# Layer norm scale and shift on the transposed side of the projections, and a buffer cleared in 13 transfers

**Trace summary.** One profiled execution on the slowest core, in us unless ns is written; L12 is line 12 of the kernel. 1 busy time (PEld: TensorE's weight loads), 2 busy tenths in 40 slices (PEclk: granted clock), 3 DMA queues, 4 the chain that ended last, 5 costly groups with the idle time before them and its releaser, 6 DMA issues. The chain is left out here.

```text
span 1852.0 us, 28114 instructions
## 1 busy us (share of the span) xinstructions
PE 1591.8 (86%) x10250; PEld 942.5 (51%) x10251; DVE 932.9 (50%) x1064; ACT 821.5 (44%) x1543; POOL 462.5 (25%) x303
## 2 busy tenths in 40 slices
PE   6786739999999999999927099999999999999970
PEld 3565413333333333333315077777777777777740
DVE  5664728999999999999485011111111111111107
ACT  3231328888888888888913011212121212121112
POOL 0132101141111111111160670633606060600015
PEclk9898869999999999999957599999999999999995
DMA  6151774333333333330040561332404040400028
GB/s 217 63 119 57 100 280 75 41 42 41 51 51 53 49 42 41 41 41 3 3 182 0 191 206 67 126 119 74 164 28 164 28 164 28 164 28 29 22 74 306
DMA packets 68081, 165.48 MB, mean 89 GB/s; under 512 B 9954, under 2 KB 12306, under 8 KB 66456
## 3 DMA queue, kind: packets, MB, share of 16 engines
q1 hardware_dynamic: 51640, 127.03, 27.0%
q10 hardware_dynamic: 11232, 20.45, 3.2%
q0 software_dynamic: 5120, 16.78, 2.5%
HBM read 115.43 MB, written 47.72 MB: 88 GB/s over the span
## 5 line engine op out<-in xcount | busy, mean ns | idle before, releaser
L687 DVE TENSOR_REDUCE arena<-psum 128x1 f32<-128x1024 f32 x512 | 624.3, 1221 | 96.7 <-PE psum L823 91.8
L568 ACT ACTIVATE arena<-psum 128x512 f32<-128x512 f32 x1024 | 555.7, 597 | 125.3 <-PE psum L889 107.1
L1354 PE MATMUL psum<-w_parts,xT_parts 128*128 x1872 | 449.7, 396 | 2.9 <-DVE xT_parts L1484 1.7
L1354 PEld LDWEIGHTS psum<-w_parts,xT_parts 128*128 128x128 f32 x1872 | 347.6, 189 | 74.5 <-issue 3.5
L905 PE MATMUL psum<-arena 128*32 128x256 f32 x4096 | 329.8, 394 | 8.9 <-ACT arena L539 8.3
L889 PE MATMUL psum<-stack_q,stack_k 50*128 50x512 f32 x1024 | 269.6, 502 | 31.7 <-DMA stack_q<-shift_low 31.4
L823 PE MATMUL psum<-stack_k,stack_q 48*128 48x512 f32 x1024 | 218.4, 408 | 22.2 <-DVE arena L687 20.5
L889 PEld LDWEIGHTS psum<-stack_q,stack_k 50*128 50x128 f32 x1024 | 105.6, 185 | 246.7 <-ACT arena L568 194.3
L1497 DVE TENSOR_TENSOR hidden<-hidden,psum 128x512 f32<-128x512 f32 x78 | 53.6, 687 | 336.0 <-PE psum L1354 336.0
L1261 POOL TENSOR_TENSOR w_parts<-w_raw,w_parts 128x4096 fp32r<-128x4096 f32 (+1 forms) x24 | 181.0, 7542 | 3.8 <-issue 0.6
L905 PEld LDWEIGHTS psum<-arena 128*32 128x32 f32 x4096 | 82.3, 108 | 183.8 <-issue 123.6
(11 more groups left out here) (152 smaller groups left out, 1170.9 us busy)
## 6 DMA issues: line engine op xcount, KB each, us to landing
w_raw<-in_w SPq DMA_DIRECT2D x16, 2048.0 KB, 8.1
stack_q<-q_parts SPq DMA_DIRECT2D x96, 256.0 KB
slots_x<-arena SPq DMA_DIRECT2D x1, 9984.0 KB, 43.6
x_rows<-slots_x ACTq DMA_DIRECT2D x39, 256.0 KB, 2.7
slots_y<-y_rows ACTq DMA_DIRECT2D x39, 256.0 KB, 2.0
w_raw<-in_wo SPq DMA_DIRECT2D x8, 1024.0 KB, 5.6
wo_half<-in_wo SPq DMA_DIRECT2D x8, 1024.0 KB, 5.1
arena<-in_wmod SPq DMA_DIRECT2D x6, 1024.0 KB, 14.8
```

Of the source, the lines that this page charges most:

```text
L568: nc.scalar.activation(probs[s % 2][:, half, h, :], unit_bank(unit), ACT.Exp, scale=DH ** -0.5).then_inc(unit_free, 1)
L687: nc.vector.tensor_reduce(peaks[:, g % 2, column:column + 1], slots[slot_of(p)].rearrange("p b n -> p (b n)"), AX, ALU.max, negate=True).t ...
L1354: last = nc.tensor.matmul(ps, xT[:, u, x_part, k, :], parts[:, buffer, at:at + CHUNK], start=k + p == 0, stop=k == KD - 1 and p == 2)
```

**Timings so far.**

| | before |
|---|---|
| median of 3 executions | 1854.19 us (1853.07 to 1859.24) |
| the profiled execution | 1853.84 us |
| its span | 1852.0 us |
| granted TensorE clock, mean | 0.929 |
| PE busy | 1591.8 us (86%) |
| DVE (VectorE) busy | 932.9 us (50%) |
| ACT (ScalarE) busy | 821.5 us (44%) |
| first projection matmul starts | 35.15 us |
| PE busy between 240 and 260 us | 0.00 us |
| clock between 240 and 260, 260 and 280 us | 0.51, 0.63 |
| clearing of `slots_x`: one transfer | 9984.0 KB, 43.6 us from issue to landing |

**Reference program.**

```python
mod = (silu(c) @ wmod).reshape(2, 6, 1, 512)
sa, ca, ga, sb, cb, gb = (mod[:, n] for n in range(6))
ga = (2 * (ga >= 0) - 1) * maximum(abs(ga), 0.25)      # gb likewise
h = layernorm(x) * (1 + ca) + sa
q, k, v = h @ Wq.T, h @ Wk.T, h @ Wv.T
probs = softmax(scores(q, k) / 4)                      # per head
a_mem = elu(q) @ memory / (elu(q) @ memory_norm)
x = x + ga * ((probs @ v) * (1 - w) + a_mem * w)       # w = sigmoid(memory_weight)
h = layernorm(x) * (1 + cb) + sb
x = x + gb * routed_moe(h)                             # top 2 of 8, gated silu
```

**Patch.** In the first stage VectorE now only subtracts the mean and divides by the deviation (one operation for a tile). Turning goes by slice of 128 features of a whole quarter, with two PSUM banks in turn. The scale (1 + ca) is now a column and is applied by the copy out of PSUM and by the operation that finds the low part. The shift is multiplied by the weights once (`project_shift`), and the result is added as a bias when a block leaves PSUM. The modulation rows come from matmuls with 2 columns instead of a broadcast operand of 128, and the gates reach all partitions through DRAM. The peaks are spread otherwise over the blocks, and the first of a block is taken ahead of the other work. The `slots_x` buffer is cleared by 13 transfers, one in each of the first 13 groups, and behind the group's second `load_shift`; the third stack and the later modulation weights are also loaded behind the first of these.

```diff
-IN_FIRST_STAGE = 16
+IN_FIRST_STAGE = 15
...
-    if j == 2 and n >= 2:
-        return [n - 2]
+    if j == 2 and n >= 4:
+        return [0] if n == 4 else [1, 2]
     if j == 3:
-        return [4 + 2 * n, 5 + 2 * n]
+        return [3 + 2 * n, 4 + 2 * n]
     return []
...
+            sp.dma_start(m.consts[:, :], dram.consts).then_inc(consts_loaded, 16)
             sp.dma_start(m.x[:, 0:4, :], xs[:, 0:4, :]).then_inc(x_loaded[0], 16)
-            sp.dma_start(m.consts[:, :], dram.consts).then_inc(consts_loaded, 16)
...
+            def spread_gates():
+
+                sp.wait_ge(gates_found, 1)
+                for n, of in enumerate((rows_a, gate_rest)):
+                    sp.dma_start(dram.gates_a[n], of[64:64 + BATCH, :]).then_inc(gates_stored, 16)
+                sp.wait_ge(gates_stored, 32)
+                for n, to in enumerate((gate_mem, m.gate_att[:, :, :])):
+                    sp.dma_start(to, dram.gates_a[n].partition_broadcast(P)).then_inc(gates_spread, 16)
+
+            def clear_slots(g):
+
+                rows = dram.slots_x.rearrange("(r p) d -> p r d", p=P)[:, 3 * g:3 * g + 3, :]
+                sp.dma_start(rows, zeros[:, None, :].to_broadcast([P, 3, D])).then_inc(slots_zeroed, 16)
...
             load_shift(0, 0)
-            load_stacks(2)
             sp.wait_ge(mem_added, TILES)
             sp.wait_ge(v_kept, QUARTERS)
-            for t in range(3):
-                sp.dma_start(wmod_b[:, t], wm[3 + t]).then_inc(wmod_b_loaded, 16)
             sp.wait_ge(zeros_set, 1)
-            sp.dma_start(dram.slots_x.rearrange("(r p) d -> p r d", p=P),
-                         zeros[:, None, :].to_broadcast([P, SLOT_TILES, D])).then_inc(slots_zeroed, 16)
             for g in range(GROUPS):
                 if g and g + 2 < GROUPS:
                     sp.wait_ge(unit_full, scores_until(STEPS * g - 1))
                     load_stacks(g + 2)
                 load_shift(g, 1)
+                if g == 0:
+                    load_stacks(2)
+                    for t in range(3):
+                        sp.dma_start(wmod_b[:, t], wm[3 + t]).then_inc(wmod_b_loaded, 16)
+                if g < SLOT_TILES // 3:
+                    clear_slots(g)
...
-            def turned_tile(i):
-
-                j, t = i // PER, i % PER
-                act.wait_ge(hT_psum, i + 1)
+            def turned_slice(j, k):
+
+                n = KD * j + k
+                act.wait_ge(hT_psum, n + 1)
                 wait(act, block_psum, BLOCKS * (j - 1))
-                nc.scalar.copy(hT[:, j % 2, HIGH, :, t * P:(t + 1) * P],
-                               ps_hT.rearrange("p (k s) -> p k s", k=KD)).then_inc(high_ready, 1)
+                nc.scalar.activation(hT[:, j % 2, HIGH, k, :], ps_hT[n % 2], ACT.Identity,
+                                     scale=scale_cols[:, k, j // 2:j // 2 + 1]).then_inc(high_ready, 1)
...
+                nc.scalar.activation(part_high[:, s % 2, :], ps_block[unit % 2], ACT.Identity,
+                                     bias=bias_cols[:, n, j // 2:j // 2 + 1]).then_inc(part_high_ready, 1)
...
-                silu_c, m.c_exp[:, :].rearrange("p (k b) -> p b k", b=BATCH)[:, :, :, None]
-                .to_broadcast([P, BATCH, KD, P])).then_inc(silu_ready, 1)
+            nc.vector.tensor_tensor(m.c_exp[:, :], m.c_exp[:, :], m.c_cols[:, :], ALU.mult).then_inc(silu_ready, 1)
...
-                b = i // TPB
-                dve.wait_ge(mod_stored, 2 + 2 * b)
-                wait(dve, hT_psum, i - 1)
-                own.done(nc.vector.scalar_tensor_tensor(
-                    h_tok[i % 2], m.x[:, i, :], m.mean[:, i:i + 1], m.mod[:, b, SCALE_A, :], ALU.subtract, ALU.mult))
-                own.sync()
-                nc.vector.scalar_tensor_tensor(
-                    h_tok[i % 2], h_tok[i % 2], m.rstd[:, i:i + 1], m.mod[:, b, SHIFT_A, :],
-                    ALU.mult, ALU.add).then_inc(h_ready, 1)
-
-            def low_tile(i):
-
-                j, t = i // PER, i % PER
-                dve.wait_ge(high_ready, i + 1)
-                nc.vector.tensor_tensor(hT[:, j % 2, LOW, :, t * P:(t + 1) * P], ps_hT.rearrange("p (k s) -> p k s", k=KD),
-                                        hT[:, j % 2, HIGH, :, t * P:(t + 1) * P], ALU.subtract).then_inc(low_ready, 1)
+                j = i // PER
+                wait(dve, hT_psum, KD * j)
+                nc.vector.tensor_scalar(x_hat[i % PER], m.x[:, i, :], m.mean[:, i:i + 1], m.rstd[:, i:i + 1],
+                                        ALU.subtract, ALU.mult).then_inc(h_ready, 1)
+
+            def low_slice(j, k):
+
+                n = KD * j + k
+                dve.wait_ge(high_ready, n + 1)
+                if n == 0:
+                    dve.wait_ge(cols_kept, 1)
+                nc.vector.scalar_tensor_tensor(hT[:, j % 2, LOW, k, :], ps_hT[n % 2], scale_cols[:, k, j // 2:j // 2 + 1],
+                                               hT[:, j % 2, HIGH, k, :], ALU.mult, ALU.subtract).then_inc(low_ready, 1)
...
+                    led = lead_peaks(j, n)
+                    if led:
+                        find_peak(led[0])
...
-            def modulate(n):
-                piece, b = pieces[n]
-                pe.wait_ge(wmod_loaded[order[piece]], 16)
-                wait(pe, mod_stored, n - 1)
+            def modulate_row(piece):
+
+                pe.wait_ge(wmod_loaded[piece], 16)
                 for k in range(KD):
-                    last = nc.tensor.matmul(ps_mod[n % 2], silu_c[:, b, k, :], wmod[:, order[piece], k, :],
+                    last = nc.tensor.matmul(ps_rows[32 * piece:32 * piece + BATCH, :], m.c_exp[:, BATCH * k:BATCH * (k + 1)],
+                                            wmod[:, piece, k, :], start=k == 0, stop=k == KD - 1)
+                last.then_inc(row_psum, 1)
+
+            def turn_row(piece, to):
+
+                rows = slice(32 * piece, 32 * piece + BATCH)
+                for k in range(KD):
+                    last = nc.tensor.transpose(to[:, k, :], rows_a[rows, k * P:(k + 1) * P], m.ident[rows, rows])
+                last.then_inc(cols_psum, 1)
+
+            def project_shift():
+
+                pe.wait_ge(cols_kept, 2)
+                pe.wait_ge(wqkv_loaded, 16)
+                for k in range(KD):
+                    nc.tensor.matmul(ps_bias[0:BATCH, :], shift_cols[:, k, :], wqkv[:, k, 0:D],
+                                     start=k == 0, stop=k == KD - 1)
+                    last = nc.tensor.matmul(ps_bias[32:32 + BATCH, 0:2 * KV], shift_cols[:, k, :], wqkv[:, k, D:WIDTH],
                                             start=k == 0, stop=k == KD - 1)
-                last.then_inc(mod_psum, 1)
-
-            def turn_tile(i):
-
-                pe.wait_ge(h_ready, i + 1)
-                wait(pe, low_ready, i)
-                wait(pe, v_kept, i // PER - 2 if i % PER == 0 else 0)
-                for k in range(KD):
-                    last = nc.tensor.transpose(ps_hT[:, k * P:(k + 1) * P], h_tok[i % 2][:, k * P:(k + 1) * P], m.ident)
+                last.then_inc(bias_psum, 1)
+
+            def turn_bias():
+
+                pe.wait_ge(bias_rows_kept, 1)
+                for n in range(BLOCKS):
+                    rows, at, to = (slice(0, BATCH), n, ps_bias_q) if n < NQ else (slice(32, 32 + BATCH), n - NQ, ps_bias_kv)
+                    last = nc.tensor.transpose(to[:, at, :], rows_bias[rows, at * P:(at + 1) * P], m.ident[rows, rows])
+                last.then_inc(bias_cols_psum, 1)
+
+            def turn_slice(j, k):
+
+                n = KD * j + k
+                pe.wait_ge(h_ready, PER * (j + 1))
+                wait(pe, low_ready, n - 1)
+                if k == 1:
+                    wait(pe, v_kept, j - 2)
+                for t in range(PER):
+                    last = nc.tensor.transpose(ps_hT[n % 2][:, t * P:(t + 1) * P], x_hat[t][:, k * P:(k + 1) * P], m.ident)
                 last.then_inc(hT_psum, 1)
...
+                    if n == 0:
+                        pe.wait_ge(low_ready, KD * j + k + 1)
+                    high, low = w_high[:, k, n * P:(n + 1) * P], w_low[k // 2][:, k % 2, n * P:(n + 1) * P]
+                    for p, (w, part) in enumerate(((high, HIGH), (low, HIGH), (high, LOW))):
+                        last = nc.tensor.matmul(ps_block[unit % 2], w, hT[:, j % 2, part, k, :],
                                                 start=k + p == 0, stop=k == KD - 1 and p == 2)
                 last.then_inc(block_psum, 1)
 
...
-            modulate(0)
-            modulate(1)
+            modulate_row(SCALE_A)
             pe.wait_ge(consts_loaded, 16)
-            turn_tile(0)
-            modulate(2)
-            turn_tile(1)
-            modulate(3)
-            turn_tile(2)
-            turn_tile(3)
-            pe.wait_ge(w_low_ready, 1)
+            pe.wait_ge(row_kept, 1)
+            turn_row(SCALE_A, ps_scale)
+            turn_slice(0, 0)
+            turn_slice(0, 1)
+            modulate_row(SHIFT_A)
```

(136 more changed lines are left out.)

92 lines of the change are left out of this document (57 added, 35 removed).

**Estimate beforehand.** TensorE was taken to set the pace in both touched stages, losing time to waits. Gains of 29.7 + 19 + 13 + 9 = 71 us were to bring 1854 us to 1783 us, range 1762 to 1808 us.

**Outcome.** Run time went down by 3.4%.

| | before | after |
|---|---|---|
| median of 4 executions | 1856.72 us (1853.07 to 1859.93) | 1792.66 us (1789.89 to 1799.59) |
| ratio, with 95% interval | | 0.9661 (0.9626 to 0.9696) |
| span of the profiled execution | 1852.0 us | 1788.1 us |
| first projection matmul | 35.1 us | 28.9 us |
| first score of the second stage | 214.5 us | 175.7 us |

The change makes the kernel 64 us faster. The start times of the profiled executions divide the 63.9 us: the first stage is 38.8 us shorter, the second goes from 711.3 to 688.0 us and gives 23.3 us, and all behind it gives 1.8 us.

The account below looks back on a forecast made before the run.

Parts of the forecast that it names:

- The wait of 29.7 us for the row maxima, taken as gained whole: Second stage, before the first group's second half: clearing in 13 pieces behind small transfers removes TensorE's whole 29.7 us wait.
- About 13 us of the 20.5 us in which the peaks' matmuls wait for a reduction: First stage: memory work between a block's two peaks and the first reduction ahead of other VectorE work save about 13 us.
- 19 us of the 21.2 us in which the transposes wait for normalised tiles: First stage: normalising a quarter's tiles ahead, one operation of about 0.42 us each, and two PSUM banks return 19 us.
- 9 us for the smaller modulation and the lead-in: Modulation: 12 matmuls replace 48, taking 18.7 us off TensorE; shift work adds about 5 us; much hidden, so 9 us counted.
- The terms for the first stage: First-stage gains expected: 19 us from transposes, 13 us from peaks and 9 us from modulation, together 41 us.
- The total forecast, 71 us: Whole kernel: gains of 29.7, 19, 13 and 9 us, from 1854 us to 1783 us.
- The rival that loads and pieces would hold up a small transfer in each group: Second stage: 6 us held up in each of 16 groups costs 96 us, ending at 1879 us; chance of slower 0.03.

**Why the prediction was right, and which of its terms were off.**

The change saves 64 us (1856.72 to 1792.66 us). Of the 63.9 us between the two profiled executions the first stage gives 38.8 us and the second 23.3 us. Two causes of about the same size carry most of it. One is the clearing of the 9984 KB buffer, which no longer stands in the DMA queue ahead of an 8 KB transfer that TensorE needs. That wait was 29.7 us, and with the old queue order put back into the changed kernel a wait of 27.0 us returned and the kernel took 1817.31 us, 24.7 us more. The other is the order of the row maxima ("peaks") in a block: put behind the other work again, they made the first stage 21.8 us longer, and the kernel took 1818.87 us, 26.2 us more. Made alone on the kernel before, the queue's order gave 16.3 us and the order of the peaks 24.7 us. So by these runs the peaks are worth at least as much as the queue, though the prediction gave 29.7 us to the queue and 13 us to them. The other 17 us of the first stage's gain belong to the turns and the lead-in.

- **The wait of 29.7 us for the row maxima, taken as gained whole.** The wait went whole, but its worth did not: the second stage shrank by 23.3 us. The missing 6 us are the clock. Before, TensorE worked 17.7 us of this stage at 1.2 GHz, and after 33.0 us; at two fifths of the time lost (169 matmuls in 32 us at half clock against 301 at full, and 113 against 183 in 20 us), the 15.3 us more cost 6.1 us. With the queue's order changed alone, the half clock lasted 57.9 us and left 12.9 us of the gain. The prediction's sum had no term for this. It was right on the mechanism, and for this kernel right that the pieces would not hold up later small transfers (the scores' idle time was 31.7 us and is 0.3 us).
- **About 13 us of the 20.5 us in which the peaks' matmuls wait for a reduction.** This term was too small: 15.5 us went (5.0 us are left), and the order was worth 21.8 us on the changed kernel and 23.0 us alone on the old one. A block of the fourth quarter took 10.13 us and takes 5.24 to 5.51 us. The idle time was read as its whole price, while behind such waits, of up to 3.8 us, the next matmuls also ran at half clock (the mean clock was 0.80 between 145 and 190 us).
- **19 us of the 21.2 us in which the transposes wait for normalised tiles.** This term was too large. Their wait fell by 15.8 us to 5.4 us, but all that the first stage gained past the lead-in, besides the order of the peaks, is 38.8 - 21.8 - 6.2 = 10.8 us. A new wait of 7.3 us took part of it: the quarter now runs into a store that stands in the queue behind the loads of the first stacks. This was to be found in the queue's order, and I looked only at the second stage for it. One operation for a tile took 0.54 us on average, not 0.42. With two operations for a tile put back, and all else as changed, the first stage was 8.9 us longer, so the single operation and the place where it stands both count.
- **9 us for the smaller modulation and the lead-in.** The first projection starts 6.2 us earlier. TensorE's modulation fell by 13.5 us and not by 18.7 us, since the 12 matmuls are 24 instructions of 0.73 us, as the 48 before stood for 24 matmuls. And the smaller modulation alone gains the lead-in next to nothing: with one PSUM bank for the turns instead of two, the first projection started at 35.0 us, where it had started before the change (35.1 us), and with two operations for a tile at 34.1 us, each time with the smaller modulation in place. The second bank and the single operation are both conditions of the gain.

The terms for the first stage made 41 us and it gave 38.8 us; the peaks gave 9 us more than their term, the transposes 8 and the lead-in 3 us less. That this total came out so near is luck. The total forecast, 71 us, is above the 64 us measured mainly by the clock's 6 us. The rival that loads and pieces would hold up a small transfer in each group fell: no such wait is in the trace. The margin was small in one group, though: with two operations for a tile put back, TensorE waited 5.9 us at the second group for a small transfer behind the third stack, the weights and the first piece.

**What to carry to other kernels.**

Look for a large transfer that nobody waits for ahead of a small one that somebody does: cut it into pieces behind the small ones, and check every later user of that queue when the work ahead of it gets faster, as the waits of 7.4 and 5.9 us here show. Where a wait of some microseconds recurs in TensorE's stream, look at the granted clock behind it: here 14.6 us of such waits cost 21.8 us. Where one long wait goes, see at which clock the work that takes its place runs, and subtract that from the gain before it is summed.

**What the hardware showed that I had not expected.**

The clock stayed at half while TensorE was fully busy. In the changed kernel it fell at 157.5 us, in a tail of short waits (TensorE busy 14.01 of 19 us between 157 and 176 us), and came back only at 208.7 us, after 32 us in which TensorE was busy for 32.00 of 32.00 us. With the queue's order changed alone, it was at half from 212.7 to 274.1 us, again with TensorE busy 20.00 of 20 us from 230 us on. In the kernel before, the dips in the fourth quarter lasted only some 3 to 7 us each. And after the long wait of the scores, which ended at 266.0 us, its full clock was back within 9 us (start and end of the stretch, its length, then busy us and instructions of PE, PEld, DVE, ACT and POOL, the granted clock, DMA share, GB/s):

```profile
266.00:275.00 9.00, 8.97 (x50) 3.11 (x52) 4.90 (x4) 4.54 (x9) 0.00 (x0) 0.52 0.00 0
275.00:283.00 8.00, 7.87 (x76) 3.01 (x73) 7.20 (x6) 7.14 (x15) 0.00 (x0) 1.00 0.01 3
```

What sets the length is open: it was not tried, and the eight traces show 17.7 to 57.9 us of work at half clock for the same instructions of the second stage. The Trainium skill, page "TensorE: Matmul & The Clock Gate", section "What's actually happening", says that activity releases the throttle; the traces agree in that the full clock came back while TensorE worked, but after 9 us of such work in one case and after more than 40 us in another.

The small transfer of 8 KB waited for the transfer of 9984 KB issued ahead of it on the same queue. Part of that wait was in its issue, which held SyncE for 26.48 us in the kernel before (the median of such an issue there is 0.59 us); its next transfer was issued only at 255.62 us. The Trainium skill, page "DMA: Bandwidth & Descriptors", section "Queues, rings and completion order", says that each DMA engine consumes a queue's descriptors in ring order; the traces agree, with 20.1 to 29.7 us for the scores behind the clearing, in the three kernels that clear the buffer in one transfer, and 7.37 us for ScalarE, whose store stood behind the loads of the first stacks.
